# Raw weights of the second routed expert loaded during the shared experts, and the next input issued behind a body's weights

## The edit

Pieces 0 to 3 (qa, gm0, gm1, gm2 of body 3) are the first users of the four raw buffers. Their loads move from the turn of body 2 to the turns of body 0 (pieces 0, 1) and body 1 (pieces 2, 3), and `next_pieces` skips them where it came to them before. The load of the next batch's x moves from behind the down weights of body i = 3 to behind the five pieces issued ahead for body i + 1, in batches 0 to 2. No computation changes.

```diff
@@ next_pieces
                     if from_scratch(s):
                         load(kind, s)
-                    else:
+                    elif before[piece[kind, s]] >= 0:
                         k = piece[kind, s]
                         stores_to(before[k])
                         raw_load(k)
@@ for s in range(NB)
                 if i == 0 and b == 0:
                     load_ctx(1)
-                if i == 3 and b < B - 1:
-                    load_x(b + 1)
                 if s + 1 == NB:
                     break
                 if i == 0:
                     next_pieces(s + 1, ("gm0", "gm1", "gm2"))
+                    if b == 0:
+                        raw_load(0)
+                        raw_load(1)
                 elif i == 1:
                     gq_load(s + 1)
                     next_pieces(s + 1, ("qa", "gm0", "gm1"))
@@
                     w_load(s + 1)
                     next_pieces(s + 1, ("gm2", "qb"))
                     next_pieces(s + 1, ("dq",))
+                    if b == 0:
+                        raw_load(2)
+                        raw_load(3)
                 elif i < NX - 1:
                     w_load(s + 1)
                     gq_load(s + 1)
                     next_pieces(s + 1, ("qa", "gm0", "gm1", "gm2", "qb"))
+                    if i == 3 and b < B - 1:
+                        load_x(b + 1)
```

## The program it belongs to

```python
u = silu(conv(in_proj_w @ ctx) + conv_b)            # 512 channels, 4 taps
dt_lo, Bm, Cm = split(x_proj_w @ u)                 # 16 rows each
delta = softplus(dt_proj_w @ dt_lo + dt_proj_b)
state = state * exp(delta * A) + delta * u * Bm     # 16 states, scanned over 512 steps
x = x + tanh(g_xattn) * ((sum(state * Cm) + D * u) * silu(layernorm(x)))

h = layernorm(x)
w = top6(softmax(h @ gate_weight.T)) -> [8 experts, 8 adapters]; soft = softmax(w), scalar = w.sum(-1)
def fused(v, W, qa, qb, scale, w):                  # a linear layer with 8 weighted rank-8 adapters
    return v @ W.T + scale * sum_k w_k * (v @ qa_k.T @ qb_k.T)
for f in range(8):                                  # routed experts, 352 hidden features
    he = h + soft[f] @ mask_up_W[f].T
    y += scalar[f] * fused(silu(fused(he, gate)) * fused(he, up), down)
y += silu(h @ sh_gate.T) * (h @ sh_up.T) @ sh_down.T   # shared, 704 hidden features
x = x + tanh(g_ffn) * y
```

## The kernel as it stood

| | before |
|---|---|
| median of 3 runs | 1671.72 us (1669.95 to 1676.72) |
| the profiled execution, its own time | 1674.17 us |
| its span | 1672.3 us |
| TensorE matmul busy (PE) | 1550.7 us, 93% |
| VectorE busy (DVE) | 1161.0 us, 69% |
| GpSimd busy (POOL) | 737.0 us, 44% |
| ScalarE busy (ACT) | 657.3 us, 39% |
| chain that ended last | PE 61%, DVE 18%, ACT 6%, issue 5%, DMA 5% |
| mean rate of the DMA | 220 GB/s |

### Profiler output for the unedited kernel

The page is one execution under the profiler, slowest core; times in us unless marked ns, Lnnn a source line. Parts: engine busy times, 40 slices in busy tenths (PEclk is TensorE's granted clock), DMA queues, the critical chain, the costliest instruction groups (busy, mean ns, idle before and its releaser), DMA issues.

```text
span 1672.3 us, 19443 instructions
## 1 busy us (share of the span) xinstructions
PE 1550.7 (93%) x6728; PEld 1134.1 (68%) x6728; DVE 1161.0 (69%) x1634; ACT 657.3 (39%) x1035; POOL 737.0 (44%) x537
## 2 busy tenths in 40 slices
PE   3777889888888899999999999999999999999999
PEld 2433467566666678777777777677777777777776
DVE  5798855698999976488888856688898643333333
ACT  5554434454554443443454244434443311111111
POOL 4388601289898811057777501187777100000000
PEclk8799989999999999999999999999999999999999
DMA  7688725788788865757656545566766357456652
GB/s 249 212 276 306 265 85 195 230 276 304 259 299 281 276 227 182 248 169 280 210 201 239 202 170 190 190 229 245 253 232 205 140 202 235 162 184 214 224 190 79
DMA packets 118929, 368.59 MB, mean 220 GB/s; under 512 B 21072, under 2 KB 48720, under 8 KB 103600
## 3 DMA queue, kind: packets, MB, share of 16 engines
q1 hardware_dynamic: 109360, 333.54, 57.6%
q10 hardware_dynamic: 9472, 33.82, 6.2%
HBM read 297.78 MB, written 68.16 MB: 219 GB/s over the span
## 4 chain that ended last, share of the span: by engine, by line
PE 61%; DVE 18%; ACT 6%; issue 5%; DMA 5%; POOL 4%; SPq 1%; ACTq 0%; DVEq 0%; POOLq 0%
PE b_g L768 14%; PE b_u L768 13%; PE b_u L860 8%; DVE ring L1533 4%; PE b_g L860 3%; PE b_q L814 3%; PE b_q L860 3%; PE b_g L832 3%; DVE ring L1539 2%; PE b_g L799 2%; DVE tt L1507 2%; DMA qat<-scr_qa 2%; POOL ring L1432 2%; PE b_g L792 1%; PE b_d L753 1%
## 5 line engine op out<-in xcount | busy, mean ns | idle before, releaser
L1432 POOL TENSOR_TENSOR ring<-du,rep 128x512 f32<-128x512 f32 x256 | 345.7, 1353 | 155.5 <-DVE du L1611 91.9
L768 PE MATMUL b_g<-xnb,gm 128*128 128x512 f32 (+1 forms) x1440 | 358.8, 398 | 1.0 <-DVE xnb L1510 0.9
L768 PE MATMUL b_u<-xnb,gm 128*128 128x512 f32 (+1 forms) x1440 | 349.8, 392 | 0.6 <-DVE xx L1507 0.6
L1533 DVE TENSOR_TENSOR_SCAN ring<-b_a,ring 128x512 f32<-128x512 f32 x256 | 310.9, 1215 | 20.9 <-POOL ring L1432 10.4
L1441 POOL TENSOR_TENSOR yx<-yx,ring 128x512 f32<-128x512 f32 x192 | 261.7, 1363 | 126.1 <-DVE ring L1539 125.3
L768 PEld LDWEIGHTS b_g<-xnb,gm 128*128 128x128 f32 (+1 forms) x1440 | 252.7, 180 | 92.0 <-issue 27.6
L768 PEld LDWEIGHTS b_u<-xnb,gm 128*128 128x128 f32 (+1 forms) x1440 | 256.8, 179 | 73.2 <-DVE xx L1507 2.0
L1001 ACT ACTIVATE b_a<-delta,a_neg 128x512 f32<-128x512 f32 x256 | 173.5, 681 | 106.7 <-DVE ring L1533 106.6
L1507 DVE SCALAR_TENSOR_TENSOR tt<-tt,b_g 128x512 f32<-128x512 f32 (+1 forms) x120 | 82.0, 683 | 187.2 <-ACT tt L1001 187.0
L860 PE MATMUL b_u<-dwt,hhl 128*128 128x512 f32 (+1 forms) x720 | 190.8, 394 | 0.8 <-issue 0.7
L1001 ACT ACTIVATE tt<-b_g 128x512 f32<-128x512 f32 (+1 forms) x120 | 71.1, 593 | 268.6 <-PE b_u L799 237.8
(11 more groups left out here) (249 smaller groups left out, 2089.6 us busy)
## 6 DMA issues: line engine op xcount, KB each, us to landing
gm<-scr_gm SPq DMA_DIRECT2D x64, 1024.0 KB, 9.2
dwt<-scr_dw SPq DMA_DIRECT2D x32, 1536.0 KB, 6.8
rep<-bc_d ACTq DMA_DIRECT2D x64, 512.0 KB, 6.2
gm<-scr_gm SPq DMA_DIRECT2D x32, 768.0 KB, 4.7
scr_gm<-gm SPq DMA_DIRECT2D x20, 1024.0 KB, 8.6
dqt<-scr_dq SPq DMA_DIRECT2D x25, 640.0 KB, 8.3
qat<-scr_qa SPq DMA_DIRECT2D x25, 512.0 KB, 9.8
raw<-in_gu SPq DMA_DIRECT2D x16, 704.0 KB, 4.7
```

What stands on the lines that cost most here:

```text
L768: i = mm(out_b[0:IW[m], :], w, v, start=(n == 0), stop=(n == 11 and not is_routed(s)))
L1432: v.tensor_tensor(ring[:, T % NRING], du[:, T % 4, :], rep[:, N % NREP, 0], ALU.mult).then_inc(pool_dbu, 1)
L1533: v.tensor_tensor_scan(w, ba[T % 2][:], w, 0.0, ALU.mult, ALU.add).then_inc(dve_scan, 1)
```

## On the chip

The kernel needs nearly the same time, 0.39% less.

| | before | after |
|---|---|---|
| median of 17 runs each | 1672.27 us (1669.95 to 1682.0) | 1665.98 us (1663.63 to 1671.67) |
| ratio | | 0.9961, 95% interval 0.9950 to 0.9972 |
| span of the profiled execution | 1672.3 us | 1663.9 us |
| TensorE matmul busy | 1550.7 us | 1549.8 us |
| VectorE / ScalarE busy | 1161.0 / 657.3 us | 1162.6 / 657.4 us |

The kernel is 0.39% faster, which on 1672.27 us is 6.5 us (4.7 to 8.4 by the interval). No engine does less work: what went away is waiting, and it went in three places.

A forecast was written before the change was run, and what follows sets the result against it. The prediction took batch 0's ScalarE and VectorE chain, which TensorE (93% busy over the span) waits for, as the bound there; 1671.7 - 4.0 - 0.3 = 1667.4 us, range 1662.0 to 1672.5 us.

The forecast's parts named there:

- The early raw load: Batch 0, second routed expert: early pieces end ScalarE's 3.98 us wait, TensorE's hole shrinks 5.96 to about 2, saving 4.0 us.
- The move of the input load: Next input behind the weights, all batches: removes no wait, only moves 1 MB to where DMA share is 0.89; zero.
- 0.3 us, for a clock that a smaller hole gives back: Batch 0, granted clock 0.91 there: a smaller TensorE hole may give back some tenths of a microsecond, counted as 0.3 us.
- The slower way: Batch 0, third and fourth routed experts: input delays raw pieces, three ScalarE stalls of 4 to 5 us, about 1681 us; slower 0.04.

## Review

### Why the time came out in the forecast range, and which step missed

The cause of the measured 6.5 us (0.39%, by its interval 4.7 to 8.4 us) is two separate sets of waits for late weights: in the first routed expert of batch 0 ScalarE, and behind it VectorE and TensorE, waited for one raw piece, and the early raw load shortened that stretch by 4.1 us; in batches 1 and 2 TensorE waited for split qa weights that stood behind the next input in the queue, and moving the input shortened those stretches by 2.4 us. What each part is worth over the whole kernel is known only roughly: alone, the first took 1668.73 us and the second 1668.45 us, against 1671.02 us.

**The early raw load, forecast at 4.0 us: right in the wait and in its size there; that all of it reaches the end is not shown.** ScalarE waited 3.98 us for the raw qa piece before it came to the logarithms that VectorE's chain to du needs, and TensorE's down product stood behind that chain. With the four pieces loaded early the stretch from the load of the second routed expert's routing weights (its w load) to that of the third's fell from 40.75 to 36.63 us, by 4.1 us, and the hole of TensorE from 5.96 to 1.87 us. It was one piece that counted: with raw qa alone loaded early the stretch was 36.65 us. The forecast went on that later steps follow and about 4 us reach the end. From the same w load to the start of batch 1 the three profiled kernels with the early piece took 334.5 to 335.2 us and the three without it 336.7 to 338.7 us, 2.9 us less on average; in the traces half-speed spells of TensorE at other places take part of the gain back. With the pieces early and the input load in its old place the kernel took 1668.73 us, ratio 0.9984 (0.9973 to 0.9995), which is 0.8 to 4.5 us: 4.0 lies inside, and so does 2.

**The move of the input load, forecast at zero "in all batches" and as removing no wait: wrong.** The forecast looked for the input's reader, VectorE two bodies later, and at the busy share of the DMA in batch 0. It did not ask who stood behind the 1 MB in the queue in batches 1 and 2. There the split qa weights of the next expert were issued 4 us after the input, and TensorE waited for them 1.74 us and 1.18 us. Over the three profiled kernels with the input in its old place, the body lasted 35.94 us in batch 1 and 35.79 us in batch 2 on average, against 34.65 or 34.66 us in all three with it moved: 1.3 + 1.1 = 2.4 us. With the input's move alone the kernel took 1668.45 us, ratio 0.9986 (0.9969 to 1.0002); 2.4 us would be 0.9986. In the three kernels with the input ahead, the qa piece landed 13.4 to 14.2 us after its issue in batch 1 and 13.2 to 13.6 us in batch 2; in the three with it moved, 11.4 to 11.7 and 10.5 to 10.8 us. The Trainium skill's page "DMA: Bandwidth & Descriptors", in "Queues, rings and completion order", says that SyncE's transfers share one row of rings and that each DMA engine takes descriptors in ring order. The traces agree: the piece lands 2 to 3 us later where the input is ahead of it.

**The sum.** 4.1 + 2.4 = 6.5 us, and the measured 0.39% of 1672.27 us is 6.5 us. That they agree to a tenth is chance, as the interval is some 2 us wide to either side and part of the 4.1 us is lost behind its stretch. The forecast had 4.0 + 0.3 and so 1667.4 us, 1.4 us above the measured median of 1665.98 us. Its range of 1662.0 to 1672.5 us also holds the kernel before, so that the time fell into it says little for the mechanism. Its 0.3 us, for a clock that a smaller hole gives back, no run shows: the granted clock over the same stretch rose from 0.92 (291.79 to 332.54 us before) to 0.95 (288.67 to 325.30 us after), but the stretch shortened by 4.1 us, hardly more than the wait of 3.98 us.

**The slower way, an input that competes with batch 0's raw pieces to the cost of some 12 us: did not happen** with the input behind all five pieces, although the DMA share from 370 to 412 us rose from 0.89 to 0.95. ScalarE's waits for raw gate and up pieces over the kernel were 6.2 us after and 7.3 us before. The fear had some ground: with the input behind the qa piece only, those waits between 320 and 440 us came to 9.0 us, against 4.8 us in the kernel before.

### What to carry to other kernels

Where an engine runs a fixed order, find the first late piece on the way to its next critical step: here 256 KB loaded earlier brought all 4.1 us of its stretch, and the three larger pieces nothing that the traces show. Ask also how much of such a gain is still there at the end: here, on average over the traces, 2.9 us at the end of batch 0. A transfer with a late reader can still be on the path, through what is queued behind it: look at the issues after it and at who waits for them, in every batch, and put it behind the last piece that is needed soon. A wait of 1 to 2 us in a stage where TensorE is otherwise full hardly shows in a busy share over the whole kernel; it stands in the list of waits.

### What the runs showed of the hardware that was not expected

TensorE's half speed falls on different stretches in runs of like code. No instruction differs in the setup, yet in the profile of the kernel before (first) and after (second) the same two matmuls took:

```profile
169.48 2.07 PE L986 MATMUL b_g<-ring,cs 128*128 128x512 f32 x2 [0.59 <-DVE ring L1539]
```

```profile
169.38 1.12 PE L992 MATMUL b_g<-ring,cs 128*128 128x512 f32 x2 [0.58 <-DVE ring L1545]
```

```profile
160.00:180.00 20.00, 16.12 (x42) 7.68 (x41) 15.26 (x18) 8.80 (x14) 15.07 (x13) 0.83 0.90 335
```

```profile
160.00:180.00 20.00, 16.26 (x56) 8.32 (x54) 17.78 (x21) 10.37 (x17) 17.73 (x15) 1.00 0.97 351
```

The granted clock of this stretch was 0.83 in one (a spell at 1.2 GHz) and 1.00 in the other (2.4 GHz throughout), after the same work with small gaps, and GpSimd and VectorE, which wait for TensorE there, did less in it: 15.07 against 17.73 us and 15.26 against 17.78 us. It made 3.0 us between the two traces, as much as half of the change's effect. Three of the profiled kernels are the same up to the w load of body 3 (the kernel before and the two that move only the input), and they issue it at 291.79, 287.81 and 293.67 us, 5.9 us apart. The Trainium skill's page "TensorE: Matmul & The Clock Gate", Part 1, says that the number of slow matmuls at the start of one and the same kernel varies between runs. These traces show slow matmuls that vary at 169 us too, long after the start. Two spans should therefore be compared stretch by stretch before their difference is ascribed to a change.
